# Weight quantised within tile 0's instructions, shared scratch stores and loads, and paired value products in a macaron block

## What was changed

- The FFN weight is loaded beside tile 0's normed values, and the nine steps from the absolute maximum to the rounding handle both in one instruction each, two tiles wide. Three steps of its own remain (its scale, twice, and the last multiplication). It is transposed in fp32, copied by ScalarE, and cut in bf16 parts only then.
- Tile 0's first FFN product is one fp32 matrix multiplication with the whole weight, in place of three bf16 ones.
- Tiles 4 to 7 are one chunk in the first FFN and the norm. For splitting, saving and loading the old chunks remain.
- Scratch and stacks are laid out by chunk, so a chunk of two tiles has one save with runs twice as long, one query load and three key loads. Where the keys of a tile lie in several chunks, a head's products are several matrix multiplications. Two key loads of tile 0 go by ScalarE's queue.
- Value products of tiles with one group a block are issued two groups at a time, and there are five slots for probabilities in place of four.
- The scheduler may pick a step that begins up to 0.45 us later, it has a lag for each save and doubled TensorE times for the first two chunks, and all its weights a step, chunk and tile (`SOONER`, `URGENT...`) have new values.

```diff
+INV_FACTOR = ("a_inv_factor", "DVE", 0.17, 0.0, None)
...
-TOP_UNITS, EXP_BANKS, SLOTS, OUTPUTS_KEPT = 2, 3, 4, 2
+TOP_UNITS, EXP_BANKS, SLOTS, OUTPUTS_KEPT = 2, 3, 5, 2
 BANKS_EACH = 2
-FACTOR_STEPS, WEIGHT_STEPS, SPLIT_STEPS = EXP_TERMS + 2, 13, 4
+FACTOR_STEPS, WEIGHT_STEPS, SPLIT_STEPS = EXP_TERMS + 3, 3, 4
...
+PATIENCE, WAIT_COST = 0.45, 2335.6
...
-FIRST_CHUNKS = [(0, 1), (1, 1), (2, 2), (4, 2), (6, 2)]
-FIRST_ON_ACT, LAST_ON_ACT = (2, 3, 4), (0, 1, 2)
+FIRST_CHUNKS = [(0, 1), (1, 1), (2, 2), (4, 4)]
+SPLIT_CHUNKS = [(0, 1), (1, 1), (2, 2), (4, 2), (6, 2)]
+EITHER_QUEUE = [(0, 2), (0, 3)]
+FIRST_ON_ACT, LAST_ON_ACT = (2, 3), (0, 1, 2)
...
+    def pv_groups(self, tile):
+        return max(2, self.block_groups(tile))
...
+                self.step("load", (c, part), "ACT" if (c, part) in EITHER_QUEUE else "SP", 0.75, [("save", c)])
...
+            engine = nodes[soonest]["engine"]
+            near = [node for node in ready if nodes[node]["engine"] == engine and start(node) <= first + PATIENCE]
+            node = max(near, key=lambda node: urge(node) - WAIT_COST * (start(node) - first))
...
-        scratch = nc.dram_tensor("qk_scratch", [TILES, 2, PARTS, D, P], bf16, kind="Internal").ap()
+        scratch = [nc.dram_tensor(f"qk_scratch{c}", [2, PARTS, D, n * P], bf16, kind="Internal").ap()
+                   for c, (_, n) in enumerate(SPLIT_CHUNKS)]
...
+        def quantised(step, c):
+            tiles, n = chunk(step, c)
+            return (slice(0, 2), 2) if step.startswith("a_") and not c else (slice(tiles.start + 1, tiles.stop + 1), n)
...
                 elif step == "load":
...
+                        sp.dma_start(by_chunk(q_stack, slice(0, PARTS_ROWS), c),
+                                     scratch[c][0].rearrange("n (d h) t -> (n d) (h t)", d=DH).unsqueeze(1)
+                                     .to_broadcast([PARTS * DH, PARTS, SPLIT_CHUNKS[c][1] * H * P])).then_inc(q_loaded[c], 16)
                     else:
...
+                elif step == "weight_copy":
+                    act.wait_ge(*after("weight_T", 0))
+                    copy(w_whole[:], bank_of("weight_T", 0)[:, 0:D], step)
...
-            weight_steps = [
-                lambda: V.tensor_reduce(w_amax[:], w, axis=AX.X, op=ALU.max, apply_absolute_value=True),
-                lambda: V.tensor_scalar(w_floor[:], w_amax[:], TINY, None, ALU.max),
-                lambda: V.tensor_scalar(w_pow2[:].bitcast(i32), w_floor[:].bitcast(i32), EXPONENT, None, ALU.bitwise_and),
...
-                lambda: V.tensor_tensor(t3, t1, t2, ALU.subtract),
-                lambda: V.tensor_tensor(w_scale[:], w_pow2[:], factor[:, 0:NB], ALU.mult),
-                lambda: V.scalar_tensor_tensor(t0, t3, -FP4_TOP, per_w_block(w_scale[:]), ALU.max, ALU.mult),
-                lambda: V.tensor_scalar(w_tmp[1][:], w_tmp[0][:], act_factor, 0.5, ALU.mult, ALU.mult),
...
+            split_steps = [
+                lambda: V.tensor_copy(ffn_wT[:, 0, :], w_whole[:]),
+                lambda: V.tensor_tensor(w_rest[:], w_whole[:], ffn_wT[:, 0, :], ALU.subtract),
+                lambda: V.tensor_copy(ffn_wT[:, 1, :], w_rest[:]),
+                lambda: V.tensor_tensor(ffn_wT[:, 2, :], w_rest[:], ffn_wT[:, 1, :], ALU.subtract),
             ]
...
-                        dve.wait_ge(ffn_w_loaded, 16)
+                        dve.wait_ge(*after("act_factor", FACTOR_STEPS - 1))
+                        V.tensor_scalar(w_factor[:], factor[:, 0:NB], act_factor, 0.5, ALU.mult, ALU.mult).then_inc(done(step, n), 1)
+                    elif n == 1:
+                        dve.wait_ge(*after("weight", 0))
+                        dve.wait_ge(*after("a_pow2", 0))
+                        V.tensor_tensor(w_scale[:], pow2[:, 0], w_factor[:], ALU.mult).then_inc(done(step, n), 1)
                     else:
-                        dve.wait_ge(*after("weight", n - 1))
...
-                    weight_steps[n]().then_inc(done(step, n), 1)
+                        dve.wait_ge(*after("weight", 1))
+                        dve.wait_ge(*after("a_rounded", 0))
+                        V.scalar_tensor_tensor(w_blocks(w_out[:]), w_blocks(rounded[:, 0]), -FP4_TOP, per_w_block(w_scale[:]),
+                                               ALU.max, ALU.mult).then_inc(done(step, n), 1)
                 elif step == "weight_split":
-                    dve.wait_ge(*(after("weight_split", n - 1) if n else after("weight_T", 0)))
+                    dve.wait_ge(*(after("weight_split", n - 1) if n else after("weight_copy", 0)))
...
+                    if step == "a_amax" and n == 0:
+                        dve.wait_ge(ffn_w_loaded, 16)
...
+                elif kind == "inv_factor":
+                    dve.wait_ge(*after("a_inv", n))
+                    dve.wait_ge(*after("act_factor", FACTOR_STEPS - 1))
+                    V.tensor_tensor(inv[:, 0:2], inv[:, 0:2], inv_factor[:], ALU.mult).then_inc(done(step, n), 1)
+                elif step == "a_scaled" and n == 0:
+                    dve.wait_ge(*after("a_inv_factor", n))
+                    V.tensor_tensor(all_blocks(scaled[:, 0:2]), all_blocks(normed[:, 0:2]), each_block(inv[:, 0:2], 2), ALU.mult)\
+                        .then_inc(done(step, n), 1)
...
+                elif step == "a_xq" and n == 0:
+                    dve.wait_ge(*after("a_rounded", n))
+                    V.scalar_tensor_tensor(w_blocks(xq_whole[:]), w_blocks(rounded[:, 1]), -FP4_TOP, per_w_block(pow2[:, 1]),
+                                           ALU.max, ALU.mult).then_inc(done(step, n), 1)
...
+                elif step == "a_y" and n == 0:
+                    pe.wait_ge(*after("weight_copy", 0))
+                    pe.wait_ge(*after("bias_row", PARTS - 1))
+                    pe.wait_ge(*after("a_xqT_copy", n))
+                    mm(bank[:, 0:D], ones_bf[:], bias_rhs[:])
+                    mm(bank[:, 0:D], xqT_whole[:], w_whole[:], start=False).then_inc(done(step, n), 1)
+                    read[shared] = after("a_x1", n)
...
-                        for key in keys:
-                            pe.wait_ge(k_loaded[key], PARTS * 16)
+                        pe.wait_ge(q_loaded[plan.split_of[i]], 16)
+                        for c in sorted({plan.split_of[key] for key in keys}):
+                            pe.wait_ge(k_loaded[c], PARTS * 16)
...
                             h = HG * g + j0 + m
-                            mm(out, q_stack[0:STACK, i, h, :], k_stack[0:STACK, keys.start:keys.stop, h, :], start=(o == 0))
+                            for part in stretches(keys):
+                                at = o * width + (part.start - keys.start) * P
+                                mm(halves[m][:, at:at + len(part) * P], of_head(q_stack, slice(0, STACK), h, range(i, i + 1)),
+                                   of_head(k_stack, slice(0, STACK), h, part), start=(at == 0))
...
+                    i, pair = n
+                    each = plan.pv_groups(i)
+                    pe.wait_ge(*after("mask", (i, (each * (pair + 1) - 1) // plan.block_groups(i))))
+                    if pair == 0:
+                        pe.wait_ge(*after("b_v_copy", plan.split_of[i]))
                         pv_bank = bank
                         read[shared] = after("o_copy", i)
...
+                    for g in range(each * pair, each * (pair + 1)):
+                        b, o = divmod(g, plan.block_groups(i))
+                        _, groups, keys, width = unit(i, HG * b)
+                        slot = probs[:, masks.index((i, b)) % SLOTS]
+                        for m, key in enumerate(keys):
+                            for j in range(HG):
+                                at = (j * len(groups) + o) * width + m * P
+                                last = mm(pv_bank[CT * j:CT * (j + 1), cols(g)], values[:, key, HG * g + j, :],
+                                          slot[:, at:at + P], start=(m == 0))
...
```

More of the change, by code:

```diff
@@ L56 @@
 HOP, OWN_HOP = 0.13, 0.06
-DMA_LAG = dict(save=2.6, load=2.8, max_rows=2.3, store=2.0)
+DMA_LAG = dict(save=2.6, load=2.8, max_rows=2.5, store=2.0)
+SAVE_LAG = [2.4, 2.4, 3.9, 4.4, 4.2]
+COLD = 2
 PE_LAG = 0.17
@@ new lines @@
+SOONER = {"a_aggr": -29.9, "a_amax": 12.6, "a_exponent": -84.1, "a_floor": -84.9, "a_inv": -39.8, "a_inv_factor": 5.3,
+          "a_nmr": -91.9, "a_normed": 16.1, "a_pow2": 33.0, "a_rounded": 0.2, "a_rounder": 37.6, "a_rstd": -46.2,
+          "a_scaled": -15.1, "a_stats": 68.6, "a_sum": 61.3, "a_var": -2.1, "a_x1": 111.1, "a_xq": 1.1, "a_xqT":
+          -46.8, "a_xqT_copy": 25.8, "a_y": 47.9, "act_factor": 1.2, "b_aggr": 62.3, "b_m1": 9.4, "b_m2": -97.9,
+          "b_nmr": -18.7, "b_normed": 1.1, "b_p1": 6.3, "b_p2": 42.5, "b_p3": 30.8, "b_qk": 62.2, "b_rstd": 58.9,
+          "b_stats": -9.9, "b_v": -13.8, "b_v_copy": -67.0, "b_var": -43.8, "b_zT": 24.0, "b_zT_copy": 36.6, "back":
+          16.0, "bias": 53.2, "bias_row": 24.3, "exp": 4.7, "load": -14.4, "mask": -22.8, "maxT": -14.3, "maxT_copy":
```

(92 more changed lines are left out.)

199 lines of the change are left out of this document (95 added, 104 removed).

## What the kernel has to compute

```python
def mxfp4_pseudo_quant(x, delta):            # blocks of 32 along the features
    xb = x.reshape(-1, 32)
    amax = max(abs(xb)); e = floor(log2(max(amax, 1e-30)))
    scale = exp2(e - 2) * exp2(0.5 * tanh(4 * delta))
    xs = xb / scale
    q = sign(xs) * fp4_round(clip(abs(xs), 0, 6))
    return (scale * q).reshape(x.shape)

def ffn(x):    # weight [128, 128], delta_w one per row and block, delta_act one number
    return mxfp4_pseudo_quant(x, delta_act) @ mxfp4_pseudo_quant(weight, delta_w).T + bias

def attn(x):   # 16 heads of 8, causal, T = 512
    q, k, v = x @ Wq.T, x @ Wk.T, x @ Wv.T
    return softmax(mask(q @ k.T * 8 ** -0.5)) @ v @ Wo.T

x = x + 0.5 * ffn(layernorm(x))
x = x + attn(layernorm(x))
x = x + 0.5 * ffn(layernorm(x))              # x: [16, 512, 128] float32
```

## Where the time went without the edit

| | before |
|---|---|
| median of 3 runs | 156.01 us (154.65 to 160.46) |
| profiled execution, its time | 155.75 us |
| span of its slowest core | 154.2 us |
| spans of the eight cores | 150.0 to 154.2 us |
| TensorE matmul busy | 107.6 us (70%) |
| VectorE busy | 101.1 us (66%) |
| ScalarE busy | 77.6 us (50%) |
| GpSimd busy | 43.6 us (28%) |
| chain that ended last | PE 43%, DVE 15%, issue 13%, DMA 12%, SyncE's queue 6% |

### Profiler output for the unedited kernel

The page is one execution under the profiler, slowest core; times in us unless marked ns, Lnnn a source line. Parts: engine busy times, 40 slices in busy tenths (PEclk is TensorE's granted clock), DMA queues, the critical chain, the costliest instruction groups (busy, mean ns, idle before and its releaser), DMA issues.

```text
span 154.2 us, 4420 instructions; the slowest of 8 cores (150.0 to 154.2 us)
## 1 busy us (share of the span) xinstructions
PE 107.6 (70%) x1379; PEld 77.5 (50%) x1379; DVE 101.1 (66%) x269; ACT 77.6 (50%) x173; POOL 43.6 (28%) x109
## 2 busy tenths in 40 slices
PE   0020137758797783999999998999977987784023
PEld 0010025636485551666787875877756765653012
DVE  4448986784757694377778568549995487044871
ACT  3356303754475601335786983498842896722010
POOL 7053236022220432020435223053351331240300
PEclk9999999999999999557999999999999999999555
DMA  1387600136725737554100000000000000110001
GB/s 18 76 222 141 135 7 0 33 81 173 205 42 154 197 95 192 173 155 124 36 4 5 6 0 7 7 0 0 4 3 7 9 0 2 38 38 17 0 0 51
DMA packets 11798, 9.49 MB, mean 62 GB/s; under 512 B 7472, under 2 KB 10288, under 8 KB 11776
## 3 DMA queue, kind: packets, MB, share of 16 engines
q1 hardware_dynamic: 11488, 9.21, 22.9%
q10 hardware_dynamic: 288, 0.00, 0.1%
HBM read 5.64 MB, written 2.10 MB: 50 GB/s over the span
## 4 chain that ended last, share of the span: by engine, by line
PE 43%; DVE 15%; issue 13%; DMA 12%; SPq 6%; POOL 4%; ACT 4%; DVEq 1%; POOLq 0%; ACTq 0%
PE bank L885 26%; PE top L885 14%; DMA qk_scratch<-qk_parts 6%; DMA bias<-L_ffn_bias 5%; SPq L525 3%; DMA q_stack<-max_T 2%; PE bank L1023 2%; SPq L520 2%; DVE exponent L837 1%; DVE scaled L822 1%; DVE rounder L832 1%; POOL b_rstd L580 1%; DVE exponent L827 1%; ACT normed L650 1%; DVE inv L816 1%
## 5 line engine op out<-in xcount | busy, mean ns | idle before, releaser
L862 DVE TENSOR_REDUCE neg_max<-top 128x2 f32<-128x768 f32 (+3 forms) x44 | 48.2, 1123 | 18.9 <-PE top L885 18.7
L685 ACT ACTIVATE probs<-bank 128x512 f32<-128x512 f32 (+1 forms) x88 | 44.1, 561 | 21.3 <-PE bank L885 21.1
L885 PE MATMUL bank<-q_stack,k_stack 96*128 96x128 bf16 x320 | 27.8, 227 | 5.2 <-DMA q_stack<-max_T 4.1
L596 POOL TENSOR_SCALAR_AFFINE_SELECT probs<-probs 128x512 f32<-128x512 f32 (+2 forms) x22 | 18.6, 847 | 37.1 <-ACT probs L685 37.1
L885 PE MATMUL top<-k_stack,q_stack 96*128 96x512 bf16 (+3 forms) x128 | 26.6, 318 | 2.0 <-DVE neg_max L862 0.7
L885 PEld LDWEIGHTS bank<-q_stack,k_stack 96*128 96x128 bf16 x320 | 21.0, 102 | 9.9 <-issue 9.2
L885 PE MATMUL bank<-probs,values 128*32 128x128 f32 x640 | 23.3, 277 | 0.4 <-ACT o_T L618 0.3
L885 PEld LDWEIGHTS bank<-probs,values 128*32 128x32 f32 x640 | 15.9, 110 | 3.6 <-issue 1.1
L885 PE MATMUL top<-causal,ident_bf 128*128 128x128 bf16 (+2 forms) x88 | 15.0, 254 | 0.0
L885 PEld LDWEIGHTS top<-causal,ident_bf 128*128 128x128 bf16 x88 | 9.0, 104 | 7.7 <-issue 2.8
L885 PEld LDWEIGHTS top<-k_stack,q_stack 96*128 96x128 bf16 x128 | 9.7, 100 | 5.6 <-issue 4.5
(11 more groups left out here) (125 smaller groups left out, 159.1 us busy)
## 6 DMA issues: line engine op xcount, KB each, us to landing
q_stack<-qk_scratch SPq DMA_DIRECT2D x8, 288.0 KB
k_stack<-qk_scratch SPq DMA_DIRECT2D x24, 96.0 KB
qk_scratch<-qk_parts SPq DMA_DIRECT2D x3, 384.0 KB, 4.3
k_stack<-k_stack SPq DMA_DIRECT2D x1, 672.0 KB
q_stack<-q_stack SPq DMA_DIRECT2D x1, 672.0 KB
x_in<-L_attn_x SPq DMA_DIRECT2D x3, 128.0 KB, 5.5
qk_scratch<-qk_parts SPq DMA_DIRECT2D x2, 192.0 KB, 2.3
out<-x_in SPq DMA_DIRECT2D x3, 128.0 KB, 2.1
```

The source lines that it names most:

```text
L596: G.affine_select(out=own, in_=own, compare_op=ALU.is_ge, fill=0.0, base=0, pattern=[[0, heads], [1, P]], channel_multiplier=-1).then_inc( ...
L685: nc.scalar.activation(probs[:, slot % SLOTS, j * width:(j + 1) * width], bank_of(step, n)[:, 0:width], ACT.Exp, scale=SCALE).then_inc(don ...
L862: V.tensor_reduce(by_head[:, j:j + BANKS_EACH, groups.start:groups.stop], by_bank[:, :, 0:len(groups) * width].rearrange("p b (g k) -> p b ...
L885: return nc.tensor.matmul(out, lhsT, rhs, start=start, stop=True, skip_group_check=True)
```

## Forecast, written ahead of the run

TensorE was taken to bound the kernel once attention has all its operands, waiting for others before that. Gains of 2.0 (start), 1.5 (queue) and 1.7 (clock) sum to 5.2, so 150.8 us, between 145.5 and 156.0.

## Timing with the edit

The edit cost 3.6% of the run time.

| | before | after |
|---|---|---|
| median | 156.32 us (154.65 to 160.46, 4 runs) | 161.62 us (160.11 to 162.26, 4 runs) |
| ratio to before | | 1.036, 95% interval 1.024 to 1.049 |
| profiled execution, its time | 155.75 us | 161.34 us |
| span of its slowest core | 154.2 us | 159.8 us |
| TensorE matmul busy | 107.6 us | 107.0 us |

Medians are of all executions, ratios of the fast ones alone, as some executions of a kernel fall into a slower state. The kernel before took 155.14 us in the session of the first four experiments and 155.16 in that of the last.

The account below looks back on a forecast made before the run.

Parts of the forecast that it names:

- The start: Kernel's lead-in: weight steps inside tile 0's instructions and splits off the way bring the first save 2.0 us sooner.
- The queue's issues: Middle, SyncE's queue: about 14 fewer issues of 0.65 us; only those ahead of the waiting maxima count, 1.5 us gained.
- The clock: After the middle gap: TensorE's 9 us at clock 0.51 costs about 4.3; 40% counted as gained, 1.7 us.
- Split products: Attention on TensorE: more matrix instructions but the same columns, put at zero.
- The way to the other side: Between batches: four-tile chunk delays second batch's operands, TensorE idles 2 us, low clock costs 4.3: 160.3 us; slower given 0.11.

Follow-up runs that it names:

- the first four experiments: Changed kernel with tile 2's maxima on ScalarE's queue (162.49 us), ahead of tiles 6, 7 loads (153.75), two chunks (161.30); kernel before, maxima behind tile 7's loads (160.47).
- the last: Changed kernel with tile 2's maxima issued ahead of the loads of tiles 6 and 7, plus tiles 2 and 3 stored and loaded each by itself: 153.13 us.

## Looking back

### Why the prediction was wrong

**The outcome.** Forecast were 150.8 us, 5 us less than before; measured were 161.62, 5.3 us more. The main cause is the place of one 12 KB transfer, the transposed row maxima of tile 2, which tile 2's scores need. The changed kernel issues it behind all eight loads of the second batch, 2.3 MB, of which 1.3 to 1.6 MB are still to be moved, at a time when TensorE has little other work left. From the issue to tile 2's first exponential it takes 12.1 us in place of 4.8 (median of the cores), and TensorE idles 7.5 us on the slowest core. With this transfer issued ahead of the last four of these loads, and nothing else altered, the changed kernel took 153.75 us, 0.8% less than the kernel before. In the kernel before, with this transfer moved behind the loads of tile 7 and nothing else altered, the time was 160.47 us; there it was late mostly by its issue, 3.6 us, and little by the bytes in front.

**The start: right in place, about right in size, but not kept.** Taking the weight's steps into tile 0's instructions was to bring the first save 2.0 us sooner. Tile 0's first sum came 2.5 us sooner and the first save 2.6 (24.8 in place of 27.4, medians of cores). In the traces of the four variants of the changed kernel the first save was issued at 25.6, 26.0, 26.0 and 26.7, and in the variant of the kernel before at 27.4, so that the gain is 0.7 to 2.6 us.

**The queue's issues: the step that failed.** The sum took 32 loads made 20 as free slots of 0.65 us each on SyncE's queue, and looked for the gain, 1.5 us, at the one transfer of maxima that waited in the profile, tile 1's. That one went out 5.3 us sooner, 2.5 of them because the maxima were ready sooner and 2.8 because the queue held them less. But the loads shrank in number only: a pair of tiles moves the same bytes, at 157 GB/s. Eight of them were issued in 6.2 us and took 15 us to move, so what was issued next waited for bytes, not for slots. Before, tile 2's maxima were issued ahead of the loads of tile 7, and of the loads in front of them 0.3 MB at most was still to be moved. Which loads stand ahead of each later transfer of maxima follows from the order of the changed kernel, which is fixed at build time, and the prediction did not follow it beyond tile 1. In place of the 1.5 us gained, the place of tile 2's maxima cost about 7 us (ratio 1.036 against 0.992). That the DMA engines' backlog counts, and not only the queue, is shown by the run with this transfer on ScalarE's queue: its packets began to move 5.4 us after the issue on the slowest core, went among those of the loads, and the kernel took 162.49 us.

By the Trainium skill, page "DMA: Bandwidth & Descriptors", section "Queues, rings and completion order", each DMA engine consumes a ring's descriptors in ring order, and takes turns between queues only after a whole packet, which on that page is a group of descriptors. The trace agrees with the first: 1.60 MB of loads move in 10 us after the issue, and the small packets only after them. With the transfer on ScalarE's queue the packets of both queues lie among one another from 71.8 on, but 12 KB in turns with 8 KB packets landed no sooner than behind them. Whether the 5.4 us ahead of the first of them fit such turns, the runs do not settle.

**Work to hide behind.** The prediction took tile 1's sooner maxima as time gained. Tile 1's last exponential did end 7.6 us sooner (62.1 in place of 69.7), but before, this work lay over the wait for tile 2's maxima, issued at 65.2. After, they are issued at 65.0, with little left to do, and TensorE's idle time comes behind this work.

**The clock: wrong.** 1.7 us were counted for a shorter stretch at the lower level. The stretch 61 to 70 did run at 1.00 in place of 0.51. The stretch 70 to 80, in which TensorE was busy for 2.28 us, and the one behind it were granted 0.66 and 0.83. With the transfer moved forward, and TensorE busy for 9.77 and 9.19 us of 60 to 70 and 70 to 80, both of these ran at 1.00, but on the same core 40 to 60 ran at 0.83 and 120 to 130 at 0.66. The mean clocks of the cores are 0.910 to 0.942 there, against 0.924 to 0.940 before: the low stretch moved, and no gain is seen in either case.

**Split products and the four-tile chunk.** That the added matrix instructions cost nothing fits the busy time of the products: 107.0 us with 1490 instructions, against 107.6 with 1379. The weight loads, which overlap them, grew from 77.5 to 85.8 us; what these may cost was not tested by itself. The way to the other side that the prediction named was the four-tile chunk, with 160.3 us, close to what came, but by another mechanism, so that the nearness is luck: TensorE waited for one tile's maxima and not for the second batch's operands. The saves of the second batch were issued late and close together (55.1 and 57.3, in place of 48.4 and 54.3), and its loads in one burst. But the chunk alone is not the cause: with it kept and the transfer moved the kernel took 153.75 us. With two chunks of two it took 161.30, under another order of the steps, in which the saves came at 47.2 and 48.3 and tile 2's maxima were ready 5 us later; how much the chunk adds to the burst is therefore open.

**What the rest is worth.** With the transfer in its better place the change gains 1.4 us by medians of the same session (155.14 against 153.75), not 5.2. The gain of the start is gone when the products for tile 2's maxima begin, 2.9 us later than before. On the slowest core the last key load of tiles 2 and 3 took 8.04 us from issue to landing. Storing and loading the two tiles separately, on top of the moved transfer, took away TensorE's wait of 2.2 us for them, but tile 1's maxima then began 2.6 us later, tile 2's did not begin sooner, and 153.13 us is not told apart from 153.75. So where the start's gain is lost stays open in part: the shared load is one of the waits, the keys of tile 1 are another.

### What to carry to other kernels

Count a bulk transfer by its bytes, not by its issues, and list for each small transfer that engines wait for what is issued in the 10 to 15 us ahead of it, on any queue. When loads are merged or their order changes, follow every such small transfer, not only the one that waited in the profile before. Before work is pulled forward, ask what wait it covered where it was.

### What the runs showed of the hardware

A 12 KB transfer issued on ScalarE's queue while SyncE's queue had a backlog of 8 KB packets moved nothing for 5.4 us (5.2 to 6.5 on the eight cores), and its last packet started 11.8 us after its issue, near the end of the backlog; on SyncE's own queue behind the same loads it took 11.47 us. Why its first packet waited so long is open. Not tried was such a transfer in larger or fewer packets. Between two loads of the burst, on SyncE's queue, tile 2's first exponential followed 5.65 us after the issue.

Issuing a load took as long for twice the bytes: three key loads 2.12 us for 96 KB each and 2.12 or 2.16 us for 192 KB each, a query load 0.77 us for 288 KB and 0.77 or 0.83 us for 576 KB. So eight issues of 6.2 us in all set going 15 us of transfer.
